# The two factors of a causal mask held in bf16 instead of fp32r, in an attention stage on one core

## The chip, the cores and the metric

One core of a Trainium2 chip. The time is device microseconds of one execution of the whole program; the kernel before took 2024.79 us (median of 3 runs, 2024.62 to 2025.74).

## What is computed

A block with adaptive layer norm, causal attention with 16 heads of 16 dimensions over 4096 tokens, and an expert feed-forward. Only the attention is touched:

```python
scores = jnp.einsum('bhqd,bhkd->bhqk', q, k) * scale
mask = jnp.where(kpos > qpos, jnp.float32(-jnp.inf), jnp.float32(0.0))
scores = scores + mask[None, None]
attn = jax.nn.softmax(scores.astype(jnp.float32), axis=-1).astype(q.dtype)
out = jnp.einsum('bhqk,bhkd->bhqd', attn, v)
```

## The kernel before, in words

The program runs `project_block` (norm, projections, rotation), `attend_block` (the attention) and `feed` (the rest) one after the other. The attention works through 32 tasks, `TASKS`: four quads of heads, and in each of them eight chunks c = 0 to 7 of 512 queries. The quads have the same work; a task grows with c, since its queries see c + 1 chunks of keys.

Each task has two sides. On the side of the maxima (`most`, L847) TensorE computes scores with queries on the partitions, and VectorE reduces each bank to row maxima (L939). A last reduction per task (L945) gives the negated maxima, GpSimd cuts them in two parts (L984, L986), TensorE transposes them (`turn`, L863), ScalarE copies them out (L916), and SyncE spreads them with eight DMAs (`spread`, L778) into extra rows of `q_aug`. Only then can the scores of this task begin. On that side (`scores`, L823) TensorE computes the scores again with keys on the partitions, the maxima already subtracted by the extra rows; ScalarE takes the exponential of each bank (L909); and TensorE multiplies the probabilities with the values (`values`, L882, in fp32), into one bank of its own, read out once per task (L923).

Scores and maxima are computed in pairs: two matmuls on the two halves of the array's rows (`RTILES`, 64 partitions each) that go to two banks. Seven of the eight banks serve the pairs. Where a block of 128 keys lies on the diagonal of its queries, the pair is a masked one: four more matmuls add the mask onto the banks, two per half of the rows. The mask is the product of two factors of 64 rows and 128 columns, `id_h` (ones on a diagonal) and `later_h` (-1e30 where a key comes later, else 0), and `half` runs over its two halves:

```python
for half in range(RTILES):
    for r in range(RTILES):
        tile = slice(r * RT, (r + 1) * RT)
        mm = nc.tensor.matmul(bank(banks[r])[:, q0:q0 + P], id_h[tile, half, :],
                              later_h[tile, half, :], start=False, stop=True, skip_group_check=True)
```

That is L831 for the scores; L855 does the same for the maxima, with the factors' places exchanged. The text calls these four matmuls with their four weight loads the mask of a pair. There are 256 masked pairs of scores and 256 of maxima, of 1152 each. Both factors are cut once at the start from fp32 into fp32r by GpSimd (L975, L977), and TensorE's first matmul of the attention waits for them.

The order of the work is written out when the program is built. `plan()` steps through a model of TensorE, ScalarE and VectorE and of the seven banks, and picks at each step one of: a pair of scores, a pair of maxima, a turn, the transposes that end a task (`norm`, L870), or the values of a step. The constants above it say what each costs; `MASK_NS` is what it adds for the mask of a pair, to TensorE's clock and to the time at which the bank is ready. From its picks come `PE_ORDER`, `ACT_ORDER`, `DVE_ORDER`, and `SP_ORDER`, the last sorted by the modelled time at which ScalarE is done with what a load or a spread waits for. Maxima may run up to four tasks ahead of scores (`LEAD`). Every engine then goes through its list in that order, held up by semaphores.

Of the kernel before, what the change touches and what calls it, by code (L numbers as in the profile page):

```python
# [20 lines left out]
BF16 = mybir.dt.bfloat16  # L21
F32R = mybir.dt.float32r
# [3 lines left out]
P = 128  # L26
# [19 lines left out]
RTILES = P // RT  # L46
# [191 lines left out]
PV_COLUMN = 1.667  # L238
WEIGHTS = {"pair": 107, "values": 15, "turn": 15}
DRAIN = {"pair": 85, "values": 115, "turn": 93}  # L240
MASK_NS, TURN_NS = 214, 436
ACT_COLUMN, ACT_FIXED = 1 / 1.4, 112
DVE_COLUMN, DVE_FIXED = 1 / 0.96, 65
PE_TO_ACT, PE_TO_DVE, ACT_TO_PE, DVE_TO_PE = 212, 212, 168, 135
# [55 lines left out]
def project(nc, sem, bank, whole, a):  # L300
    with ExitStack() as ctx:
        v_all = ctx.enter_context(nc.sbuf_tensor("v_all", [P, QUADS, S // P, JH, VW], F32))
        with ExitStack() as mine:
            project_block(nc, sem, bank, mine, a, v_all)
        with ExitStack() as mine:
            attend_block(nc, sem, bank, mine, a, v_all)
# [406 lines left out]
def attend_block(nc, sem, bank, ctx, a, v_all):  # L713
    def sb(name, shape, dt=F32):
        return ctx.enter_context(nc.sbuf_tensor(name, shape, dt))
# [2 lines left out]
    q_aug = sb("q_aug", [P, QRING, JP, CW], F32R)  # L718
    prob = sb("prob", [P, PROBS, JH, CW])
    o_sb = sb("o_sb", [P, 2, CW])  # L720
    id_h = sb("id_h", [P, RTILES, P], F32R)
    later_h = sb("later_h", [P, RTILES, P], F32R)
    mx = sb("mx", [P, QRING, RTILES, JP, TILES, CHUNKS])
    nm = sb("nm", [P, QRING, RTILES, JP, TILES])
    nm_p = sb("nm_p", [P, QRING, P], F32R)
# [925 lines left out]
```

## Time and profile before

| | |
|---|---|
| median of three runs | 2024.79 us |
| span of the profiled execution, first to last instruction | 2020.1 us |
| difference of the two | 4.7 us |
| attention, from TensorE's first matmul in it to its last output | 151.5 to 1697.7 us |
| busy over the whole span | PE 92%, DVE 82%, ACT 68%, POOL 12% |
| mean granted TensorE clock | 0.955 of full |

No time is listed for the profiled execution beside its span, so a span is turned into a time here by adding the 4.7 us. A busy TensorE is one with a matmul in its pipeline, so 92% doesn't say that the array was fed for 92%; the other engines' shares can be read as they stand.

### The profile page before, as it was taken

The page shows a single profiled execution, that of the slowest core. Times are in us where ns is not written, and L with a number is a line of the kernel's source. Part 1 is how long each engine was busy: PE and PEld are TensorE (multiplying, and loading weights), DVE is VectorE, ACT ScalarE, POOL GpSimd, SP SyncE. Part 2 cuts the span into 40 slices and gives each one's busy share as a digit, 9 for nine tenths or more (in the row PEclk, how much of TensorE's full clock was granted, in tenths as well). Part 3 has the DMA queues.
Part 4 walks back from the last instruction along what each step waited for, and adds up shares of the span by engine and source line. Part 5 has one row for each costly group of instructions (what it writes and reads, how often), then busy time and mean ns, then how long its engine had stood idle before and what let it go on. Part 6 is the DMA issues. An engine that isn't in the chain of part 4 may idle for free. (4 is left out here: it accounts for less than half of the span.)

```text
span 2020.1 us, 37035 instructions
## 1 busy us (share of the span) xinstructions
PE 1865.9 (92%) x13128; PEld 940.6 (47%) x13128; DVE 1653.3 (82%) x2905; ACT 1367.6 (68%) x2739; POOL 243.2 (12%) x219
## 2 busy tenths in 40 slices
PE   7837888898899999999999999999999998889998
PEld 4524333343444443444444344544444334658886
DVE  5967888898899999989999999989999911548886
ACT  3422555575677778877777878787777896666553
POOL 4720000000000000000000000000000000854442
PEclk9976888898999999989999999999999999989999
DMA  5862000000003000000120000001000003212330
GB/s 170 229 183 68 26 18 18 18 4 15 18 19 88 18 9 10 10 1 11 42 48 17 10 10 1 11 16 28 2 2 2 1 2 121 93 50 94 105 104 32
DMA packets 61020, 87.11 MB, mean 43 GB/s; under 512 B 10196, under 2 KB 34260, under 8 KB 60856
## 3 DMA queue, kind: packets, MB, share of 16 engines
q1 hardware_dynamic: 60856, 84.90, 14.3%
q8 instruction: 106, 1.74, 0.4%
q14 instruction: 58, 0.48, 0.1%
HBM read 58.19 MB, written 20.97 MB: 39 GB/s over the span
## 5 line engine op out<-in xcount | busy, mean ns | idle before, releaser
L939 DVE TENSOR_REDUCE mx<-banks 128x1 f32<-128x512 f32 (+3 forms) x2304 | 1311.4, 638 | 147.2 <-PE banks L847 116.6
L909 ACT ACTIVATE prob<-banks 128x512 f32<-128x512 f32 (+3 forms) x2304 | 1114.7, 595 | 354.9 <-PE banks L823 273.1
L882 PE MATMUL banks<-prob,v_all 128*17 128x512 f32 (+3 forms) x4608 | 576.9, 574 | 0.0
L847 PE MATMUL banks<-k_aug,q_aug 48*128 48x512 f32 (+3 forms) x2304 | 515.8, 443 | 54.8 <-POOL later_h L977 28.7
L823 PE MATMUL banks<-q_aug,k_aug 52*128 52x512 f32 (+3 forms) x2304 | 523.5, 452 | 44.2 <-DMA q_aug<-m_rows 40.2
L823 PEld LDWEIGHTS banks<-q_aug,k_aug 52*128 52x128 f32 x2304 | 228.6, 189 | 437.8 <-ACT prob L909 277.2
L847 PEld LDWEIGHTS banks<-k_aug,q_aug 48*128 48x128 f32 x2304 | 232.7, 190 | 307.9 <-ACT prob L909 202.4
L984 POOL CAST nm_p<-nm 128x16 fp32r<-128x16 f32 x32 | 6.8, 212 | 1454.2 <-DVE nm L945 1454.2
L882 PEld LDWEIGHTS banks<-prob,v_all 128*17 128x17 f32 x4608 | 77.3, 95 | 153.0 <-ACT prob L909 83.3
L855 PEld LDWEIGHTS banks<-id_h,later_h 64*128 64x128 f32 x1024 | 95.7, 195 | 2.8
L855 PE MATMUL banks<-id_h,later_h 64*128 64x128 f32 x1024 | 95.4, 260 | 0.0
L831 PEld LDWEIGHTS banks<-later_h,id_h 64*128 64x128 f32 x1024 | 90.4, 189 | 4.9
L831 PE MATMUL banks<-later_h,id_h 64*128 64x128 f32 x1024 | 91.3, 254 | 0.0
L1529 DVE TENSOR_TENSOR hid_lo<-hid,hid_hi 128x512 fp32r<-128x512 f32 x64 | 56.7, 911 | 23.9 <-ACT hid_hi L1467 23.0
L953 DVE RECIPROCAL l_inv<-banks 128x16 f32<-128x16 f32 x32 | 8.0, 249 | 74.5 <-PE banks L870 74.5
L676 PE MATMUL banks<-hT,w_qk 128*128 128x512 f32 x128 | 59.4, 619 | 1.9 <-ACT hT L602 1.9
L454 POOL TENSOR_TENSOR rest<-qk,cs 128x1024 f32<-128x1024 f32 x16 | 53.6, 3369 | 32.4 <-ACT qk L612 32.4
L1467 ACT ACTIVATE w_hi<-w_s 128x1024 fp32r<-128x1024 f32 x28 | 28.0, 1051 | 41.9 <-PE banks L1358 41.9
L1358 PE MATMUL banks<-xe_hi,w_hi 128*128 128x512 f32 x128 | 51.7, 404 | 3.2 <-DVE xe_lo L1520 3.2
L1358 PE MATMUL banks<-xe_lo,w_hi 128*128 128x512 f32 x128 | 52.1, 407 | 0.0
L1492 ACT ACTIVATE hid<-banks,b_s 128x512 f32<-128x512 f32 x64 | 44.0, 687 | 11.5 <-PE banks L1358 9.7
L1358 PE MATMUL banks<-xe_hi,w_lo 128*128 128x512 f32 x128 | 51.1, 399 | 0.0
(117 smaller groups left out, 1377.9 us busy)
## 6 DMA issues: line engine op xcount, KB each, us to landing
parts_scratch<-p SPq DMA_DIRECT2D x64, 256.0 KB, 4.1
w_s<-in_w SPq DMA_DIRECT2D x16, 1024.0 KB, 5.4
xs<-in_x SPq DMA_DIRECT2D x16, 512.0 KB, 4.5
q_aug<-parts_scratch SPq DMA_DIRECT2D x64, 128.0 KB, 2.5
k_aug<-parts_scratch SPq DMA_DIRECT2D x64, 128.0 KB
cs<-in_rope SPq DMA_DIRECT2D x8, 512.0 KB, 5.8
q_aug<-parts_scratch SPq DMA_DIRECT2D x64, 64.0 KB, 2.6
k_aug<-parts_scratch SPq DMA_DIRECT2D x64, 64.0 KB
```

What stands on the lines that cost most here:

```text
L454: nc.gpsimd.tensor_tensor(rest[:, par, eo, :, :], qk[:, eo, :, :], cs[:, par, 1:2, :].broadcast_to([P, 2, CW]), ALU.mult)\
L676: mm = nc.tensor.matmul(bank(QK_BANKS + 2 * eo + b), w_qk[:, h, eo, b, :], hT[:, off % 2, h, :], start=(h == 0), stop=(h == HALF - 1))
L823: mm = nc.tensor.matmul(bank(banks[r])[:, q0:CW], keys[rows], q_aug[rows, n % QRING, b, q0:CW], start=True, stop=True)
L831: mm = nc.tensor.matmul(bank(banks[r])[:, q0:q0 + P], id_h[tile, half, :], later_h[tile, half, :], start=False, stop=True, skip_group_chec ...
L847: mm = nc.tensor.matmul(bank(banks[r])[:, 0:width], q_aug[rows, n % QRING, b, t * P:(t + 1) * P], k_aug[rows, b, key_slot(n, kc)[0], 0:wid ...
L855: mm = nc.tensor.matmul(bank(banks[r])[:, t * P:width], later_h[tile, half, :], id_h[tile, half, :], start=False, stop=True, skip_group_ch ...
L882: mm = nc.tensor.matmul(pv[32 * j:32 * j + VW, q0:CW], v_all[:, g, kb, j, :], prob[:, s % PROBS, j, q0:CW], start=(kb == 0), stop=(s == LA ...
L909: nc.scalar.activation(prob[:, s % PROBS, j, q0:CW], bank(from_bank)[:, q0:CW], ACT.Exp, scale=float(HD) ** -0.5).then_inc(act_read, 1)
L939: nc.vector.tensor_reduce(mx[:, n % QRING, r, b, t, kc:kc + 1], bank(from_bank)[:, 0:unit_width(i)], AX_X, ALU.max).then_inc(dve_read, 1)
L1358: mm = nc.tensor.matmul(out, lhs(p), rhs(q), start=start and n == 0, stop=stop and n == len(PASSES) - 1)
L1492: nc.scalar.activation(hid[:, k % HB, :], bank(k % HB), ACT.Gelu, bias=b1_s[:, off % 2, k:k + 1]).then_inc(h_act, 1)
L1529: nc.vector.tensor_tensor(hid_p[1][:, k, :], hid[:, k % HB, :], hid_p[0][:, k, :].bitcast(F32), ALU.subtract).then_inc(h_lo, 1)
```

## The change

The factors' tiles get another type, and the planner's price for a mask falls from 214 to 130. Matmuls, their number, the banks and the engines are the same; the casts at L975 and L977 now write bf16. -1e30 stays a very large negative number in bf16, and 0 and 1 are exact.

```diff
@@ -238,7 +238,7 @@
 PV_COLUMN = 1.667
 WEIGHTS = {"pair": 107, "values": 15, "turn": 15}
 DRAIN = {"pair": 85, "values": 115, "turn": 93}
-MASK_NS, TURN_NS = 214, 436
+MASK_NS, TURN_NS = 130, 436
 ACT_COLUMN, ACT_FIXED = 1 / 1.4, 112
 DVE_COLUMN, DVE_FIXED = 1 / 0.96, 65
@@ -718,8 +718,8 @@
     o_sb = sb("o_sb", [P, 2, CW])
-    id_h = sb("id_h", [P, RTILES, P], F32R)
-    later_h = sb("later_h", [P, RTILES, P], F32R)
+    id_h = sb("id_h", [P, RTILES, P], BF16)
+    later_h = sb("later_h", [P, RTILES, P], BF16)
     mx = sb("mx", [P, QRING, RTILES, JP, TILES, CHUNKS])
```

## Rows read from the trace of the kernel before

**Rows 1.** Busy time by stretch: the four quads' maxima, then what follows the last.

```profile
151.50:542.20 390.70, 337.47 (x2441) 150.49 (x2441) 331.86 (x598) 221.06 (x461) 3.11 (x14) 0.86 0.08 23
542.20:901.90 359.70, 349.01 (x2740) 155.79 (x2736) 333.38 (x601) 276.41 (x572) 3.57 (x16) 0.98 0.08 23
901.90:1262.00 360.10, 355.83 (x2858) 158.84 (x2856) 332.99 (x602) 281.64 (x587) 3.58 (x16) 1.00 0.08 20
1262.00:1621.70 359.70, 355.94 (x2846) 157.67 (x2846) 332.26 (x599) 283.25 (x592) 3.58 (x16) 1.00 0.03 9
1621.70:1697.70 76.00, 73.08 (x555) 23.79 (x551) 1.46 (x5) 71.97 (x157) 0.45 (x2) 0.98 0.01 1
```

The columns are: the stretch and its length in us, then PE, PEld, DVE, ACT and POOL busy with their instruction counts, the granted clock, the DMA share and GB/s.

**Rows 2.** Groups of instructions, the whole span: the maxima and the two masks.

```profile
L939 DVE TENSOR_REDUCE mx<-banks 128x1 f32<-128x512 f32 (+3 forms) x2304 | 1311.4, 638 | 147.2 <-PE banks L847 116.6
...
L855 PE MATMUL banks<-id_h,later_h 64*128 64x128 f32 x1024 | 95.4, 260 | 0.0
...
L831 PE MATMUL banks<-later_h,id_h 64*128 64x128 f32 x1024 | 91.3, 254 | 0.0
```

**Rows 3.** Who waited for whom, the whole span: us in total, times, longest us.

```profile
PEld banks L823 <- ACT prob L909: 277.2, 425, 1.7
ACT prob L909 <- PE banks L823: 273.1, 389, 7.9
PEld banks L847 <- ACT prob L909: 202.4, 353, 1.7
DVE mx L939 <- PE banks L847: 116.6, 199, 7.0
...
ACT prob L909 <- PE banks L831: 74.7, 90, 7.8
...
PE banks L823 <- DMA q_aug<-m_rows: 40.2, 8, 5.4
...
DVE mx L939 <- PE banks L855: 24.4, 34, 9.6
```

**Rows 4.** Timeline of TensorE, masked pairs back to back: start us, length us.

```profile
256.40 0.33 PE L847 MATMUL banks<-k_aug,q_aug 48*128 48x256 f32 x2
...
256.74 0.28 PE L823 MATMUL banks<-q_aug,k_aug 52*128 52x128 f32 x2
...
257.08 0.34 PE L847 MATMUL banks<-k_aug,q_aug 48*128 48x256 f32 x2
...
258.27 0.42 PE L847 MATMUL banks<-k_aug,q_aug 48*128 48x384 f32 x2
...
258.67 0.49 PE L847 MATMUL banks<-k_aug,q_aug 48*128 48x512 f32 x2
```

**Rows 5.** Timeline of TensorE, pairs without a mask, and values between them.

```profile
420.77 0.40 PE L847 MATMUL banks<-k_aug,q_aug 48*128 48x512 f32 x2
421.00 0.40 PE L823 MATMUL banks<-q_aug,k_aug 52*128 52x512 f32 x2
421.33 1.05 PE L882 MATMUL banks<-prob,v_all 128*17 128x512 f32 x8
422.31 0.50 PE L847 MATMUL banks<-k_aug,q_aug 48*128 48x512 f32 x2
422.64 0.40 PE L823 MATMUL banks<-q_aug,k_aug 52*128 52x512 f32 x2
```

**Rows 6.** The cast of a factor: length min/median/max ns, first and last start.

```profile
L977 POOL CAST later_h<-o_sb x1: 400/400/400, 150.9 to 150.9; 128x256 fp32r<-128x256 f32 x1
```

**Rows 7.** Timeline of all engines where task 1's maxima are done.

```profile
183.19 0.17 DVE L945 TENSOR_REDUCE nm<-mx 128x16 f32<-128x32 f32 x1
...
184.73 5.81 SPq L778 DMA_DIRECT2D q_aug<-m_rows  x8
...
191.71 1.22 PE L823 MATMUL banks<-q_aug,k_aug 52*128 52x512 f32 x4 [5.40 <-DMA q_aug<-m_rows]
...
194.07 1.29 DVE L939 TENSOR_REDUCE mx<-banks 128x1 f32<-128x512 f32 x2 [4.11 <-PE banks L847]
```

## The prediction

> **What bounds the kernel now.** First I cut the span where the quads end, at the reduction that closes the maxima of tasks 7, 15, 23 and 31 [rows 1]. The reader should see three quads that take 359.7, 360.1 and 359.7 us, with VectorE busy for 332 to 333 us of each, or 92.5%; a first quad with the same work that takes 390.7; and a last stretch of 76.0 us in which VectorE is done and TensorE and ScalarE finish the scores. The attention's end is therefore VectorE's list of maxima, plus the idle time that the others put into it, plus a tail. Second, the groups: the maxima alone are 1311.4 us of VectorE [rows 2], and nothing in the diff shortens them. What is left to win is VectorE's idle time, 27 to 28 us in each of the three quads and 59 us in the first, and a piece of the tail. Third, the waits say who makes VectorE idle: TensorE, 199 times at a plain pair and 34 times at a mask, 141.0 us together [rows 3]. TensorE is not simply the bound either: it found its banks still being read by ScalarE 425 + 353 = 778 times [rows 3]. The engines pass the lead back and forth through seven banks, so a shorter mask helps only where TensorE is the late one.
>
> **The mask now.** Masked pairs that follow one another without a wait show its price [rows 4]. A 384-wide pair of maxima with its mask takes 258.67 - 258.27 = 0.40 us, a 256-wide one 0.34 (256.74 - 256.40), so 128 columns stream in some 0.06. A 512-wide pair without a mask takes 421.00 - 420.77 = 0.23 [rows 5]; at 384 columns it would take 0.17, and the mask adds 0.23. The 128-wide masked pair tells how this is made up: 0.34 us (257.08 - 256.74) for three layers (the pair and the two halves of the mask), 0.113 each, of which 0.055 is streaming and the other 0.06 a weight load that isn't hidden. Two layers are 0.226, the same price. With 512 masked pairs this is 116 us of TensorE.
>
> **The mask in bf16.** No matmul of that type is in the trace, so I bound it. At best the loads vanish behind the streams: two streams of 0.055, 0.11 a mask, 0.115 less than now, 59 us in all. At worst nothing gets shorter, and going from one form of operand to another costs what it costs around the values: the pair ahead of them takes 421.33 - 421.00 = 0.33 and not 0.23, and the one behind them 422.64 - 422.31 = 0.33 as well [rows 5]. That is 0.10 at each crossing, 0.20 a mask, or 102 us more. The rows nearest to the case are those of the mask itself. If half the bytes halve the load that shows, a mask is 2 x (0.055 + 0.03) = 0.17; if the rest hides too it is 0.11. I take the middle, 0.14, a saving of 0.085 x 512 = 44 us of TensorE. The values keep both of their crossings, and a mask shares array halves with its pair, which speaks for no crossing at it.
>
> Here the Trainium skill speaks on both sides, on one page. "TensorE: Matmul & The Clock Gate", section "LDWEIGHTS (loading the stationary operand)", has a load's time follow from the number of columns alone; by that a bf16 load of 128 columns is as long as before, and the saving is 0. Its section "Weight-path perf modes" has 128-column loads of a type other than fp32 go about twice as fast as measured there, and no faster for fp32; by that the saving is 2 x 0.03 a mask, an estimate of 31 us of TensorE. No row here shows a 2-byte load, so the trace can't choose.
>
> **What of it reaches the end.** A saving on TensorE is passed on if VectorE is the next to wait, and lost if TensorE next waits for a bank that ScalarE reads. VectorE waited for TensorE 233 times, TensorE for ScalarE 778 times [rows 3]: 233 of 1011, or 0.23. So 44 x 0.23 = 10 us of VectorE's list. The ends: only the 34 waits that a mask itself ended get their 0.085, 3 us; or all 44 pass. In the tail ScalarE is 95% busy and TensorE 96% [rows 1]; eight masked pairs of the last task lie there, 8 x 0.085 = 0.7 us, and scores that got ahead earlier take more out of it, since ScalarE waited for TensorE 389 + 90 times [rows 3]. I put 2 us on the tail, with ends of 0 and 4 (76.0 - 71.97, the time in which ScalarE isn't busy there).
>
> **The rest, edits at nothing.** The two casts write half the bytes; the one shown takes 0.40 us [rows 6], and TensorE's first matmul waits for them, so the whole effect is within 0.4 us either way. MASK_NS touches every list: the first pairs are all masked, so from the first task on the planner may pick differently, on TensorE, ScalarE, VectorE and SyncE's queue. No instruction is added, and the eight DMAs of a spread stay eight (5.81 us on the queue [rows 7]). A load that is listed ahead of a spread and waits for scores would hold that spread, and with it the next task's scores; the list is sorted by the times those waits end, so I cost this at nothing. The cover is the lead of the maxima. What an order is worth: quads 1 to 3 run the same work with different neighbours and differ by 0.4 us [rows 1], so I take 0; the ends are all the idle time that an order could fill (some 80 us in three quads) and the 31 us by which quad 0 is longer than they are.
>
> **The sum.** The profiled span is 2020.1 us, 4.7 below the median of the runs. 2020.1 - 10 - 2 = 2008.1, and with the 4.7 us **2012.8 us**, 0.6% faster. Measurements of this kernel can tell about 0.2%, 4 us, from no change.
>
> **Rivals.**
> - *A toll at every mask* (the slower side). If the array must empty between fp32r and bf16, each mask pays up to 0.10 twice. It decides once a crossing costs over 0.045, when the saving of 0.085 is eaten. At the full 0.10, with the loads shortened as I take them, a mask costs 0.115 more, 59 us of TensorE; 0.23 of it is 14 us on VectorE's list, and the tail gains nothing: 2039 us. For it: the 0.10 beside the values. Against it: there the tile changes too, from halves of the rows to all of them.
> - *The order brings a stall to a later quad.* When maxima end with no lead, the scores wait for the spread: from 183.19 to 191.71 in task 1, with VectorE idle for 4.11 us after it [rows 7]. Eight such waits total 40.2 us [rows 3], seven of them in quad 0, which is 31 us longer than its sisters: 4.4 us each, the lower clock (0.86) included [rows 1]. Three new stalls undo the forecast; seven in one quad make 2044 us. Against it: the later quads show none.
> - *The load doesn't shrink.* Then 0.226 stays, TensorE is as before, and only a new order made with a wrong price is left: 2025 us, give or take 6. This is the case of the skill's column rule in the section on LDWEIGHTS.
> - *TensorE decides everywhere.* If its waits for banks only mirror an order laid out for dearer masks, all 44 us come through: 1981 us. For it: PE is busy for 356 of 360 us in quads 2 and 3 [rows 1]. Against it: the 11 us of a quad's 128 masked pairs would have to come out of the 27 that VectorE is idle in it, though ScalarE is what TensorE waits for.
>
> **How the numbers follow.** Forecast 0.55 (its own range 1999 to 2022), toll 0.10, stalls 0.09, no shorter load 0.15, full pass 0.11. Faster by over 0.2%: 0.49 of the forecast, 0.11, and 0.03 of the unchanged load, 0.63. Within 0.2%: 0.04 and 0.07, 0.11. Slower: the tolls, the stalls, 0.05 of the unchanged load and 0.02 of the forecast, 0.26. For 8 in 10 I leave out the full pass beyond 32 us and the upper halves of toll and stalls: 1993 to 2036.
>
> **What would show it.** Right: masked 384-wide pairs some 0.31 apart in place of 0.40; L831 and L855 shorter in their weight loads; quads 1 to 3 at 356 to 358 us; fewer waits of VectorE at L855; as many or more waits of TensorE for ScalarE; still seven or eight waits for the spread. Wrong: pairs at 0.40 (no shorter load) or beyond (toll); a wait for the spread after 542 us and before the last task; a quad that falls by over 10 us, which would make TensorE the bound that I say it is not.

## The result, and the profile after

The changed kernel took 2033.89 us (median of 4 runs, 2031.98 to 2037.4) beside 2024.70 before: a ratio of 1.0049 with a 95% interval of 1.0036 to 1.0062. It is slower by 0.5% where 0.6% faster was forecast. The profiled execution has a span of 2032.5 us. In the last round of runs (the prices of 190 and 175 and the last two kernels below) 12 runs of the kernel before took 2021 to 2026 us and 7 took 2032 to 2035, as long as the changed kernel, at a lower granted clock (0.945 to 0.950 in place of 0.950 to 0.955), so the ratios of that round have wide intervals, and its kernels are better compared with each other.

The masks did get cheaper where nothing else holds TensorE up. Here is TensorE's timeline at two such places, at the full clock: a masked 384-wide pair of scores and the next pair, and a 128-wide one and the next (start us, length us):

```profile
657.91 0.33 PE L823 MATMUL banks<-q_aug,k_aug 52*128 52x384 f32 x2
658.09 0.29 PE L831 MATMUL banks<-later_h,id_h 64*128 64x128 bf16 x4
658.18 0.47 PE L847 MATMUL banks<-k_aug,q_aug 48*128 48x512 f32 x2
...
1027.51 0.22 PE L823 MATMUL banks<-q_aug,k_aug 52*128 52x128 f32 x2
1027.57 0.29 PE L831 MATMUL banks<-later_h,id_h 64*128 64x128 bf16 x4
1027.67 0.48 PE L823 MATMUL banks<-q_aug,k_aug 52*128 52x512 f32 x2
```

The 384-wide pair takes 658.18 - 657.91 = 0.27 us in place of 0.40 [rows 4], and the 128-wide one 1027.67 - 1027.51 = 0.16 for its three layers in place of 0.34. That is 0.053 a layer, which leaves nothing for a weight load in the open. At such a place a mask adds 0.10 us now, not 0.23. If all 512 stood so, some 0.12 x 512 = 61 us of TensorE would go, an estimate and the best end of the bound; the first run below shows that most don't stand so. Line L831 shows the loads themselves (count; min/median/max ns), before and after: a median of 187 ns and of 96.

```profile
L831 PEld LDWEIGHTS banks<-later_h,id_h x1024: 184/187/335, 168.5 to 1693.6; 64*128 64x128 f32 x171
```

```profile
L831 PEld LDWEIGHTS banks<-later_h,id_h x1024: 92/96/148, 167.3 to 1706.2; 64*128 64x128 bf16 x171
```

Where did the time go? The same cut by quads as [rows 1], in the changed kernel (stretch and length, then PE, PEld, DVE, ACT, POOL busy, granted clock, DMA share, GB/s):

```profile
150.30:544.60 394.30, 337.67 (x2453) 137.16 (x2453) 331.94 (x599) 221.03 (x462) 3.14 (x14) 0.84 0.08 22
544.60:906.40 361.80, 349.63 (x2806) 138.01 (x2805) 332.59 (x601) 282.58 (x587) 3.60 (x16) 0.99 0.08 23
906.40:1271.30 364.90, 353.37 (x2860) 139.76 (x2858) 332.64 (x602) 283.27 (x590) 3.60 (x16) 0.99 0.07 19
1271.30:1635.70 364.40, 352.88 (x2842) 139.82 (x2840) 332.02 (x598) 283.55 (x590) 3.60 (x16) 0.99 0.03 9
1635.70:1709.50 73.80, 67.30 (x478) 19.75 (x475) 1.30 (x5) 63.92 (x139) 0.45 (x2) 0.93 0.01 1
```

VectorE is busy for as long as before in every quad, and all four quads are longer. So VectorE idles more. The waits (us in total, times, longest us) say for whom:

```profile
PEld banks L823 <- ACT prob L909: 297.2, 465, 1.7
...
PEld banks L847 <- ACT prob L909: 246.7, 422, 1.7
DVE mx L939 <- PE banks L847: 131.2, 201, 5.7
...
PE banks L823 <- DMA q_aug<-m_rows: 53.2, 11, 6.2
...
DVE mx L939 <- PE banks L855: 28.6, 36, 9.7
```

Eleven waits for a spread, 53.2 us, where there were eight, 40.2 us [rows 3]. One of the new ones stands at the end of quad 1, in the timeline of all engines:

```profile
906.14 0.28 DVE L945 TENSOR_REDUCE nm<-mx 128x16 f32<-128x128 f32 x1
...
910.61 0.27 ACT L916 ACTIVATE m_rows<-banks 32x128 f32<-32x128 f32 x1 [0.92 <-PE banks L863]
911.03 15.35 SPq L778 DMA_DIRECT2D q_aug<-m_rows  x14
...
917.64 1.22 PE L823 MATMUL banks<-q_aug,k_aug 52*128 52x512 f32 x4 [4.71 <-DMA q_aug<-m_rows]
...
920.60 1.29 DVE L939 TENSOR_REDUCE mx<-banks 128x1 f32<-128x512 f32 x2 [5.72 <-PE banks L847]
```

Task 15's maxima are complete at 906.14. TensorE transposes them, ScalarE copies them at 910.61, and SyncE issues the spread (its line joins these eight DMAs with six of the next task's). TensorE has reached task 15's scores by then, which stand ahead of further maxima in its order; it waits 4.71 us, and VectorE, with nothing left to reduce, 5.72. This is the stall of [rows 7], which quad 0 always had, in a place where it was not. The other two new waits are those of tasks 23 and 31, 4.40 us at 1281.2 and 4.10 at 1644.9. The granted clock is lower there too: after TensorE's 4.71 us without work, 0.52 of full was granted in the next 8.4 us, close to the lower of the two levels (1.2 and 2.4 GHz).

```profile
917.60:926.00 8.40, 8.35 (x43) 2.85 (x43) 3.77 (x6) 5.94 (x12) 0.00 (x0) 0.52 0.01 2
```

### The profile page after: what moved, and what is told of

Same layout as the page of the kernel before. It is cut to its first block and busy times, and to the rows that moved or that the text cites. A ratio compares the mean times of both kernels' runs of the same rounds, so it can differ in the third digit from the quotient of the medians.

```text
span 2032.5 us, 37033 instructions
## 1 busy us (share of the span) xinstructions
PE 1854.3 (91%) x13128; PEld 868.4 (43%) x13128; DVE 1652.0 (81%) x2905; ACT 1367.4 (67%) x2739; POOL 243.5 (12%) x219
## 5 line engine op out<-in xcount | busy, mean ns | idle before, releaser
L847 PE MATMUL banks<-k_aug,q_aug 48*128 48x512 f32 (+3 forms) x2304 | 524.7, 452 | 63.8 <-POOL later_h L977 28.9
L823 PE MATMUL banks<-q_aug,k_aug 52*128 52x512 f32 (+3 forms) x2304 | 525.3, 456 | 56.6 <-DMA q_aug<-m_rows 53.2
L855 PE MATMUL banks<-id_h,later_h 64*128 64x128 bf16 x1024 | 77.9, 228 | 0.0
L831 PE MATMUL banks<-later_h,id_h 64*128 64x128 bf16 x1024 | 75.6, 225 | 0.0
L454 POOL TENSOR_TENSOR rest<-qk,cs 128x1024 f32<-128x1024 f32 x16 | 53.6, 3371 | 31.0 <-ACT qk L612 31.0
L1358 PE MATMUL banks<-hid_lo,w_hi 128*128 128x512 f32 x128 | 51.0, 398 | 0.0
L1358 PE MATMUL banks<-hid_hi,w_hi 128*128 128x512 f32 x128 | 50.4, 394 | 0.0
```

Source lines behind the costliest of these rows:

```text
L454: nc.gpsimd.tensor_tensor(rest[:, par, eo, :, :], qk[:, eo, :, :], cs[:, par, 1:2, :].broadcast_to([P, 2, CW]), ALU.mult)\
L823: mm = nc.tensor.matmul(bank(banks[r])[:, q0:CW], keys[rows], q_aug[rows, n % QRING, b, q0:CW], start=True, stop=True)
L847: mm = nc.tensor.matmul(bank(banks[r])[:, 0:width], q_aug[rows, n % QRING, b, t * P:(t + 1) * P], k_aug[rows, b, key_slot(n, kc)[0], 0:wid ...
L855: mm = nc.tensor.matmul(bank(banks[r])[:, t * P:width], later_h[tile, half, :], id_h[tile, half, :], start=False, stop=True, skip_group_ch ...
L1358: mm = nc.tensor.matmul(out, lhs(p), rhs(q), start=start and n == 0, stop=stop and n == len(PASSES) - 1)
```

## The experiments

The change has two parts, the types and the planner's price. My theory after the result was that the types help and the new order loses more than they give, at the waits for the spread; the main rivals were that bf16 costs something beside the mask, and that the order is worse all over, not at those waits. What the planner does at the three quad ends can be counted in TensorE's list: how many items behind the turn of a task its first pair of scores stands.

```
                              task 15  task 23  task 31
before (214)                       18       35       16
changed kernel (130)                5        5        5
MASK_NS 100                         5        5        5
MASK_NS 175                         5        5        6
MASK_NS 190                        20       22       16
130, 7000 for the three tasks      13       16       12
130, 7000 for all tasks            16       16       12
two queues, 4200, 214              27       35       16
two queues, 4200, 130               7       14        5
```

**One part at a time.** First the types alone.

```diff
-MASK_NS, TURN_NS = 130, 436
+MASK_NS, TURN_NS = 214, 436
```

> The bf16 factors with the planner's old price of 214, so the order of before. Theory (the types help, the new order loses it): masked pairs as short as in the changed kernel (0.28 us for 384 columns in place of 0.40), eight waits for the spread as before, and 2010 to 2020 us, below the kernel before. Rival (the types themselves cost something beside the mask, in the pairs next to it or by a lower granted clock): 2030 us or more, as the changed kernel.

Measured: 2009.89 us, ratio to before 0.9924 (0.9910 to 0.9938), at the lower edge of the range expected. The waits for the spread are eight, 40.0 us:

```profile
PEld banks L823 <- ACT prob L909: 283.8, 456, 1.0
...
PEld banks L847 <- ACT prob L909: 210.7, 384, 1.7
...
PE banks L823 <- DMA q_aug<-m_rows: 40.0, 8, 5.1
```

By quads:

```profile
152.40:539.80 387.40, 333.38 (x2443) 134.54 (x2443) 331.61 (x598) 220.41 (x461) 3.12 (x14) 0.86 0.08 23
539.80:899.90 360.10, 347.99 (x2740) 139.12 (x2736) 332.95 (x601) 276.31 (x572) 3.60 (x16) 0.97 0.09 23
899.90:1255.80 355.90, 350.37 (x2858) 140.63 (x2856) 332.64 (x602) 281.40 (x587) 3.61 (x16) 1.00 0.08 20
1255.80:1612.60 356.80, 351.35 (x2846) 140.04 (x2846) 331.87 (x599) 283.04 (x592) 3.60 (x16) 1.00 0.03 9
1612.60:1686.80 74.20, 71.71 (x555) 21.40 (x551) 0.94 (x4) 71.84 (x157) 0.45 (x2) 1.00 0.01 2
```

Quads 0, 2 and 3 are 3 to 4 us shorter than [rows 1], with nearly the same numbers of instructions in the same order; quad 1, at 360.1 us, is not. These are the pairs of [rows 4] at 256.40, 256.74 and 257.08, in this run:

```profile
252.78 0.37 PE L847 MATMUL banks<-k_aug,q_aug 48*128 48x256 f32 x2
...
253.09 0.30 PE L823 MATMUL banks<-q_aug,k_aug 52*128 52x128 f32 x2
...
253.44 0.39 PE L847 MATMUL banks<-k_aug,q_aug 48*128 48x256 f32 x2
```

The first takes 0.31 us in place of 0.34, the second 0.35 in place of 0.34: at the very place where I had read the price, next to nothing is saved. The two traces can be compared pair by pair, since the order is the same. Of 465 masked pairs that ran at the full clock in both, 30 are shorter by 0.10 us or more and 138 no shorter at all; the mean is 0.027 us from the start of a pair to the next item's. For 512 pairs that is 14 us, an estimate, and not 61. On the mean of these pairs the mask starts 0.011 us later behind its pair than with fp32r, so no crossing of 0.10 between the two types is paid there. What holds most pairs up in bf16 isn't shown.

Then the order alone: the changed kernel with its types back at fp32r.

```diff
-    id_h = sb("id_h", [P, RTILES, P], BF16)
-    later_h = sb("later_h", [P, RTILES, P], BF16)
+    id_h = sb("id_h", [P, RTILES, P], F32R)
+    later_h = sb("later_h", [P, RTILES, P], F32R)
```

> The fp32r factors with the planner's price of 130, so the order of the changed kernel. Theory (the order loses): slower than both, 2034 to 2050 us, with waits for the spread at the ends of quads 1, 2 and 3, a little shorter than in the changed kernel since masks slow the scores down too. Rival (the types cost): 2022 to 2027 us, as before.

Measured: 2054.11 us, ratio 1.0142 (1.0124 to 1.0159), a little above the range expected, with eleven waits for the spread, 53.6 us, no shorter than in the changed kernel. So the types take 14 us off in the old order (2024.3 to 2009.9) and 20 in the new one (2054.1 to 2033.9), and the order adds 24 to 30. The rival of dear types falls.

**Is it the wait?** The planner counts 2400 ns from the end of the copy of the maxima to the scores; the trace above has 917.64 - 910.61 = 7.0 us from the copy's start, 6.8 from its end.

```diff
-NM_NS, CUT_NS, NORM_NS, SPREAD_NS, LOAD_NS = 100, 1150, 700, 2400, 2600
+NM_NS, CUT_NS, NORM_NS, SPREAD_NS, LOAD_NS = 100, 1150, 700, 7000, 2600
```

> The changed kernel with SPREAD_NS, the planner's time from the copy of the turned maxima to the scores, at 7000 in place of 2400; the traces have 6.9 to 7.0 us there. Theory (scores that catch up with the maxima and wait for a spread which the planner takes for short): TensorE gets 12 or more items to do between the turns of tasks 15, 23 and 31 and their first scores, where it has 5 now; the waits for the spread there go, those of quad 0 shrink, and the time falls to 2005 to 2018 us. Rival (the loss is the neighbours that the new order gives all over, not those waits): 2028 us or more.

Measured: 1988.62 us, ratio 0.9818 (0.9802 to 0.9833), better than expected. The waits of TensorE for a spread fall to 7.2 us in all. But 28 of the 46 us of span that this gains come from quad 0, which goes from 394.3 to 366.1 us: it had its stalls before the change as well.

```profile
150.60:516.70 366.10, 335.16 (x2429) 137.18 (x2431) 330.56 (x599) 218.86 (x461) 3.10 (x14) 0.87 0.09 24
```

To separate them, the next kernel tells the planner the truth for the three late tasks alone.

```diff
-            rows[turn[1]] = act + SPREAD_NS
+            rows[turn[1]] = act + (7000 if turn[1] in (15, 23, 31) else SPREAD_NS)
```

> The changed kernel, with the planner's time from copy to scores at 7000 for tasks 15, 23 and 31 alone and 2400 for the others. TensorE then has 13, 16 and 12 items between those tasks' turns and their first scores, in place of 5 each; the order of quad 0 stays. Theory (the three waits at the quads' ends are what the new order loses): quad 0 as in the changed kernel, 392 to 396 us; quads 2 and 3 at 355 to 358 us in place of 364.8 and 364.5; 2010 to 2017 us. Rival (the neighbours all over): quads 1 to 3 keep 362 us or more, 2027 us or more.

Measured: 2020.45 us, ratio to before 0.9982 (0.9972 to 0.9992). By quads:

```profile
151.50:543.90 392.40, 335.93 (x2452) 136.65 (x2453) 331.83 (x598) 220.88 (x462) 3.12 (x14) 0.85 0.08 22
543.90:905.00 361.10, 349.17 (x2806) 137.90 (x2804) 332.54 (x602) 282.57 (x587) 3.56 (x16) 0.99 0.09 23
905.00:1263.70 358.70, 351.25 (x2815) 138.84 (x2813) 331.62 (x601) 279.28 (x581) 3.58 (x16) 0.99 0.07 20
1263.70:1619.80 356.10, 350.02 (x2848) 139.24 (x2846) 332.12 (x599) 283.49 (x592) 3.57 (x16) 1.00 0.03 9
```

Two of the three late waits are left, about 1 us each, and the one of task 23 is gone:

```profile
916.29 1.68 PE L823 MATMUL banks<-q_aug,k_aug 52*128 52x512 f32 x4 [0.92 <-DMA q_aug<-m_rows]
...
1629.62 1.65 PE L823 MATMUL banks<-q_aug,k_aug 52*128 52x512 f32 x6 [1.05 <-DMA q_aug<-m_rows]
```

Quads 0 and 1 stay within 2 us of the changed kernel, quads 2 and 3, in which the waits of tasks 15 and 23 lie, fall by 6.2 and 8.3 us. The median is 3 us above the range expected: of the 24 us that the new order lost, these places hold 13. The rest is outside them, most of it in quad 0, which takes 5 us more here than with the old order, and 7 more in the changed kernel. The wait of task 31 lies in the tail of the changed kernel, which is as long as with the old order (73.8 us and 74.2) though it holds 8 us less of ScalarE's work (63.92 and 71.84).

**A true price or a lead?** A lower price, near what a mask adds at its best place:

```diff
-MASK_NS, TURN_NS = 130, 436
+MASK_NS, TURN_NS = 100, 436
```

> The changed kernel with MASK_NS at 100, about what a mask is seen to add in the changed kernel (some 0.10 us). Theory (a cheaper price only lets the scores catch up): the same 5 items between turn and scores at tasks 15, 23 and 31, 2028 to 2040 us. Rival (the price of 130 was wrong, and the planner needs the true one): below the kernel before, 2020 us or less.

Measured: 2033.62 us, ratio 1.0045 (1.0030 to 1.0060). A price nearer to that alone doesn't help. Two prices on either side of the step in the table, 190 and 175 in that line, ask whether the loss grows with the price or comes with the step:

> bf16 factors with MASK_NS at 190, everything else as in the changed kernel. The planner then puts 20, 22 and 16 items between the turns of tasks 15, 23 and 31 and their first scores. Theory (the lead of the maxima at the quads' ends decides, not the price's truth): near the run with 214, 2007 to 2014 us, no quad from the second on over 362 us. Rival (the order worsens smoothly as the price falls): a third of the way from 214 to 130, 2017 us or so.

> The same with MASK_NS at 175: 5, 5 and 6 items there. Theory: near the changed kernel, 2026 to 2036 us, 15 us or more above the run with 190 though the price differs by 15 only. Rival (smooth): 2020 us or so, within 5 us of the run with 190.

Measured: 2011.71 us for 190, ratio 0.9931 (0.9907 to 0.9955); 2032.22 us for 175, ratio 1.0029 (1.0011 to 1.0047). Quads 1 to 3 of the first, then of the second:

```profile
543.10:900.70 357.60, 345.82 (x2766) 138.24 (x2762) 332.08 (x601) 278.60 (x577) 3.56 (x16) 0.99 0.09 23
900.70:1256.30 355.60, 348.59 (x2846) 139.18 (x2844) 332.54 (x601) 282.71 (x590) 3.58 (x16) 1.00 0.07 20
1256.30:1611.30 355.00, 349.27 (x2832) 139.27 (x2832) 331.88 (x599) 280.04 (x585) 3.57 (x16) 1.00 0.03 9
```

```profile
541.20:904.20 363.00, 351.70 (x2816) 139.96 (x2816) 332.51 (x602) 282.79 (x586) 3.59 (x16) 0.98 0.08 23
904.20:1269.70 365.50, 355.43 (x2864) 141.49 (x2858) 333.15 (x602) 283.98 (x592) 3.59 (x16) 0.98 0.07 19
1269.70:1633.60 363.90, 354.04 (x2844) 140.67 (x2840) 332.52 (x599) 283.56 (x590) 3.59 (x16) 0.98 0.03 9
```

15 ns of modelled price are worth 20.5 us, and no run of the one comes near a run of the other (2010 to 2016 us, 2031 to 2036). TensorE waits for a spread 8 times at 190 and 11 times at 175, as in the two kernels compared. The loss is a step, not a slope. But not all of the step lies at the waits: quad 1, which ends before the first of the new ones, is 5.4 us longer at 175, with more scores in it (586 instructions of ScalarE in place of 577).

**The wait itself.** Half of each spread goes to GpSimd's queue, with semaphores of its own; the order is that of the changed kernel.

```diff
-                for r in range(RTILES):
+                for r in range(1):
...
+            def spread_half(n):
+                pool.wait_ge(act_read, ACT_AT["turn", n, None])
+                rows = slice(RT + KROWS, RT + ROWS)
+                for t in range(TILES):
+                    first = (t * RTILES + 1) * MCOLS
+                    pool.dma_start(q_aug[rows, n % QRING, :, t * P:(t + 1) * P].bitcast(F32),
+                                   m_rows[first:first + MCOLS, n % 2, :].unsqueeze(1)
+                                   .broadcast_to([MCOLS, JP, P])).then_inc(rows_in2[n % QRING], 16)
...
+                spread_half(n)
```

> The changed kernel, order and prices untouched, but the four spreads of the second half of the rows are issued on GpSimd's queue beside SyncE's four. Theory (eleven waits for a spread hold up the scores, and 5.1 us of its 7 are the eight issues on one queue): the time from copy to scores falls from 7.0 to some 4.5 us, quad 0 by 12 to 25 us, the later quads by 2 to 4 us each, and the time to 1995 to 2020 us. Rival (the wait is not for the issues, or GpSimd's queue is slower): copy to scores stays at 7 us or grows, 2030 us or more.

Measured: 2008.42 us, ratio to before 0.9929 (0.9915 to 0.9942). Task 1's copy to its scores, where line numbers are a few higher (L920 is the copy, L826 the scores):

```profile
183.10 0.27 ACT L920 ACTIVATE m_rows<-banks 32x128 f32<-32x128 f32 x1 [1.45 <-PE banks L866]
183.39 2.74 SPq L779 DMA_DIRECT2D q_aug<-m_rows  x4
...
183.66 2.32 POOL L997 DMA_DIRECT2D q_aug<-m_rows  x4 [1.99 <-ACT m_rows L920]
...
187.30 1.22 PE L826 MATMUL banks<-q_aug,k_aug 52*128 52x512 f32 x4 [3.15 <-DMA q_aug<-m_rows]
```

187.30 - 183.10 = 4.2 us in place of 7.0. The eleven waits stay eleven, and fall from 53.2 to 24.7 us. With the same order and the same masks, 2.8 us less in the chain is worth 25 us. That shows what the waits cost, but not the new ones alone: quad 0 gives 17 of it, with a length of 377.2 us.

**Does the fix need the types, and the types the fix?** The kernel before with 7000:

> The kernel before (fp32r, 214) with 7000 in place of 2400 for the time from copy to scores. Theory: the later quads have no such waits to lose, so they keep 358 to 361 us, and only quad 0 falls, to 365 to 370 us; 1998 to 2006 us. With the changed types on the same setting at 1986 to 1991 us, the types are then worth about 15 us here too. Rival (the setting helps only an order laid out for cheap masks): 2020 us or more.

Measured: 1996.15 us, ratio 0.9870 (0.9855 to 0.9885), 2 us below the range expected. And bf16 with the price of 214 and 7000:

> bf16 factors, the old price of 214 and 7000 for the time from copy to scores. Theory: what the price of 130 lost was the wait for the spread; where the planner knows that wait, 130 and 214 come out alike, 1984 to 1994 us, within 5 us of the run with 130. Rival (130 lays out a worse order in itself): faster than the run with 130 by over 8 us.

Measured: 1983.15 us, ratio 0.9809 (0.9796 to 0.9823). The types take 13 us off here too. Against 130 with 7000 it is 5.5 us faster, between the two expectations, though its five runs spread from 1978.6 to 1987.3: some of the difference between the prices may not be in the waits.

**A version that beats both.** bf16, 214, two queues and 4200 for the time that two queues take; then the same with 130.

> A version that should beat both: bf16 factors, the price of 214, spreads on two queues, and 4200 for the planner's time from copy to scores, as the run with two queues showed it (4.2 us). Theory: no wait for a spread over 2 us, quad 0 at 358 to 364 us, 1975 to 1985 us. Rival (once the waits are in the plan, a shorter chain gains nothing more): 1981 to 1990 us, as with one queue and 7000.

> The same with the price of 130: 7, 14 and 5 items between the turns of tasks 15, 23 and 31 and their scores. Theory: with the chain at 4.2 us in truth and in the plan, the price of 130 does no more harm than a few us: within 10 us of the run with 214. Rival (130 lays out a worse order in itself): 15 us or more above it.

Measured: 1982.27 us, ratio 0.9779 (0.9751 to 0.9808), and 1988.86 us, ratio 0.9809 (0.9780 to 0.9838). The first is 2.2% faster than the kernel before (1.9 to 2.5) and 2.5% faster than the changed one. Two of its seven waits for a spread are over 2 us, the longest 2.75, where none was expected. And it is only 1 us below one queue with 7000, less than those runs spread, so once the wait is in the plan the shorter chain gives nothing that these runs can tell, as the rival had it. The price of 130 costs 6.6 us there, not 24.

## Why the prediction was wrong

- **The mask's price was mis-sized.** I took 0.14 us between bounds of 0.11 and 0.43; where nothing else holds TensorE up it is 0.10, and the load that shows, which was to be halved, is gone: 0.053 a layer. But I multiplied the price of the best-placed pairs by 512. Pair by pair, in the same order, the mean saving is 0.027 us, 14 us and not 44.
- **What of it reaches the end** came out right by luck. With the old order the types bring VectorE's list of maxima (the sum of the four quads) from 1470.2 to 1460.2 us: 10 us, as in the sum, and the tail from 76.0 to 74.2, as forecast. The whole is 2009.9 us beside the forecast of 2012.8. But the 0.23 that I worked out from the counts of waits was to be a share of 44 us. The 10 us are 0.16 of the 61 from the best-placed pairs, and 0.7 of the 14 from the pairs' mean. A saving too large times a share too small gave the right product.
- **The step that failed is "so I cost this at nothing. The cover is the lead of the maxima.", said of MASK_NS and the lists.** It costs 24 us. My argument was that three quads with different neighbours took the same time, so the neighbours don't matter. Where the plan knows the wait they matter less, 5.5 and 6.6 us between the two prices; but those three quads had the lead in their later tasks, and nothing in them could show what happens without it. A cheaper mask makes the planner let the scores catch up with the maxima at the end of each quad, 5 items behind the turn in place of 16 to 35, and there they wait for the spread. That place accounts for 13 of the 24 us, as the three-task kernel shows; the cause of the rest is open.
- **The rival that came true** is the stall brought to later quads, to which I gave 0.09. Its place and its mechanism were right. Its price of 4.4 us was taken from quad 0's excess; the quads of the two stalls that the three-task kernel shortens or removes fell by 6.2 and 8.3. I held against it that the later quads show none, and that was misread: the eighth of the waits in [rows 3] lies in quad 1, at 550.94 us, where task 7's scores stand 5 items behind its turn in the kernel before. So my sign of being wrong, a wait after 542 us, was there before the change, and the trace already held a quad's end without a lead. The time from issue to scores, 7.0 us, could be read from [rows 7], beside the 2400 ns that stand in the code.

```profile
550.94 1.22 PE L823 MATMUL banks<-q_aug,k_aug 52*128 52x512 f32 x4 [4.98 <-DMA q_aug<-m_rows]
```

- **The toll and the unchanged load** are out: with the old order the masked pairs are shorter on the mean, and so is the record of a load. The two rules cited in the prediction stood against each other there. The one on faster loads for types other than fp32 (the Trainium skill, "TensorE: Matmul & The Clock Gate", section "Weight-path perf modes") agrees with the trace: that record goes from a median of 187 to 96 ns.
- **TensorE decides everywhere** is out as well: 44 us were to come through, and 14 did. With the types in the old order TensorE waited 456 + 384 times for banks that ScalarE read, against 778 before.
- **Small slips** change nothing: by [rows 1] VectorE idles 26.3 to 27.4 us in quads 1 to 3, not 27 to 28, and the toll would decide from 0.0425 a crossing (half of 0.085), not 0.045. Of the 4.7 us between span and median only 1.8 to 1.9 belong to the span, as every later run has them; the rest is the difference between two executions.

Open is quad 0: with prices from 100 to 190 it takes 390 to 394 us, and 387 with 214 in bf16. It has the same number of waits in all of them. The granted clock over it, 0.86 with 214 and 0.84 with 130, 175 and 190, may hold a part; why it differs isn't shown.

## What to carry to other kernels

When a constant of a planner changes along with the code that it prices, cost the order as a change of its own, and look in the plan for the place with the least lead: read from the trace how long the chain behind it takes, and compare that with what the planner believes. Equal times of like stretches say nothing about an order in which the lead they share is used up. When a planner's model is corrected in one place, its other wrong constants can do more harm than before. And a price read where an instruction stands best is not its mean: before multiplying it by the count, look at how many stand so.

## What the runs showed of the hardware

I had not expected that the weight load of a bf16 matmul, and that of the fp32r pair behind it, can vanish altogether: three layers of 128 columns in 0.16 us at 1027.51, where fp32r alone took 0.34 for the same. Nor that matmuls of the two types could follow one another on one bank with no cost at the crossing that these rows can show, and at most 0.011 us on the mean of 465 pairs. Eight DMAs on SyncE's queue cost 637 ns each to issue, 5.1 us of a 7.0 us chain; on GpSimd's queue (L997, with two queues) the same DMA took 583 ns, and the two ran side by side.

```profile
L778 SPq DMA_DIRECT2D q_aug<-m_rows x256: 637/637/661, 161.8 to 1629.7; - x128
```

```profile
L997 POOL DMA_DIRECT2D q_aug<-m_rows x128: 583/583/803, 160.6 to 1613.3; - x128
```
